# Projections ahead of the scores, and stacks copied from SBUF to SBUF, in a windowed attention kernel with its FFN

## The chip, the cores and the metric

One Trainium2 chip, all 8 cores. Each core takes one half (1024 tokens) of one of 4 sequences and shares nothing with the others while it runs. The metric is device time in microseconds (us) of the slowest core. Engines are named as the profile names them: PE (TensorE matmuls), PEld (its weight loads), DVE (VectorE), ACT (ScalarE), POOL (GpSimd), SP (SyncE, here the issuer of nearly all DMAs). SPq is SP's queue of DMA issues.

## What is computed

```python
q = (x @ wq.T + bq).reshape(B, S, H, D)      # B, S, HID = 4, 2048, 256; H = 16 heads, D = 16
k = (x @ wk.T + bk).reshape(B, S, H, D)
v = (x @ wv.T + bv).reshape(B, S, H, D)
loc = jnp.einsum('bnihd,bnjhd->bnihj', qw, kw) * scale      # scores within windows of 128 tokens
scores = scores.at[...].set(loc)                             # all other scores are 0, not -inf
gi = jnp.arange(0, S, S // G)                                # 64 global tokens, one in 32
scores = scores.at[...].add(gsc)                             # plus global with global
out = einsum(softmax(scores), v) @ wo.T + bo
x = layernorm(x + out)
# FFN: xr, xk mix a token with the token before it
r = sigmoid(xr @ W_r.T); out = r * (square(relu(xk @ W_k.T)) @ W_v.T)
x = layernorm(x + out)
```

Since scores outside a window are zero, not absent, each softmax row also takes in the other 1920 tokens: their values enter as one sum per window ("rest"), and global tokens as a correction ("cor"). The FFN needs the token before a core's first one, so each core also computes one row of the other half (the "halo").

## The kernel before

**Tiles and stages.** A core has NW = 8 windows of 128 tokens, in NCH = 4 chunks of 2 windows. The scores need close to float32 precision from bf16 matmuls. So for each chunk c, `unit(2c)` projects q and `unit(2c + 1)` projects k (12 matmuls of 256 columns each, into PSUM banks A and C), and each result is split into three bf16 parts: `first_part` (ACT, from PSUM), `rest_of` (DVE, what is left), `second_part` (ACT), `third_part` (DVE or POOL). The parts of one unit lie in `parts[:, U % 4]`, 128 partitions x 3 x 512. `v_unit(w)` projects v of window w and `v_out` copies it to `va_all`.

**Stacks.** A score matmul contracts over 96 partitions: 6 blocks (rows) of 16 partitions in `stack[c % 3]`, one tile for q and one for k, where row r of q meets row r of k (high x high, high x middle, and so on). Getting from `parts` (128 partitions = 16 head dims x 8 heads) to the stacks (16 head dims per row, heads along the row) is a change of partitions, done by DMA. Before, it goes through DRAM: `store_parts(U)` writes 384 KB to `parts_dram`, and after it has landed `load_stack(U)` issues three loads, of 3, 2 and 1 rows (48, 32 and 16 partitions, 384, 256 and 128 KB), for q and again for k: 1.5 MB written into a chunk's stacks.

**Windows.** `scores(w, g)` (4 heads each, g = 0 to 3, PSUM tile S) is followed by DVE's `maximum`; the maxima, corrected (`negm`), are split and transposed (`max_transposed`), copied by ACT (`maxima_copy`, tile `mT`), and sent by `load_maxima(w)`, two DMAs of 4 KB, into two more rows of the q stack. `scores_T(w, g)` (tile T) waits for that in `m_in`, and gives the transposed scores with the maxima taken off; ACT's `exps` and PE's `times_v` follow, then attention output, norm and FFN.

**What sets the order.** Each engine has its own order, written out by hand. After a prologue, a loop over steps s = 2 to 8 has, on PE, `scores(s)`, `scores_T(s - 1)`, `times_v(s - 1)`, the output of window s - 2, and pieces of the FFN. `unit(4)` and `unit(5)` stand between the scores of window 1, `unit(6)` and `unit(7)` in steps 2 and 3, `v_unit(4)` to `v_unit(7)` between `times_v(0)` and step 4. All DMAs but one are issued by SP and queue behind each other in its order. `halo_qk`, `halo_v` and `v_rest` (the sum over other windows, `vr_sb`) stand before or among the scores of window 0. `vr_sb` goes out to `vrest_dram` and comes back spread over all partitions (`load_vrest`), for POOL's `others(t)`.

Of the kernel before, what the change touches and what calls it, by code (L numbers as in the profile page):

```python
# [46 lines left out]
RUNS = [[(0, 3), (0, 2), (0, 1)], [(0, 3), (1, 2), (2, 1)]]  # L47
# [21 lines left out]
def slot(kind, part):  # L69

    return 2 - part if kind else part


# [6 lines left out]
def build(nc, xT, xoT, x_tok, x_row, xgT, wq, wk, wv, wo, wr, wk2, wv2, bqk, bv, bo, mu_rk, keep, out):  # L80
# [3 lines left out]
    parts_dram = nc.dram_tensor("parts_dram", (NCH, 2, 3, 128, KC * CT), bf16, kind="Internal").ap()  # L84
    cor_dram = nc.dram_tensor("cor_dram", (GOWN, COR), f32, kind="Internal").ap()
# [4 lines left out]
    with ctx:  # L90
# [27 lines left out]
        same_a = sb("same_a", [2 * GOWN, GOWN])  # L118
        same_b = sb("same_b", [2 * GOWN, GOWN])
# [159 lines left out]
        parts_out = [sem(f"parts_out{p}") for p in range(NPARTS)]  # L279
        stack_in = [sem(f"stack_in{p}") for p in range(NCH)]  # L280
        neg_out, neg_in, cor_out, cor_in = sem("neg_out"), sem("neg_in"), sem("cor_out"), sem("cor_in")
# [63 lines left out]
        def _(sp):  # L345
# [6 lines left out]
            sp.dma_start(bv_row[:, :], bv.partition_broadcast(128)).then_inc(bv_in, 16)  # L352
            sp.dma_start(xo_sb, xoT).then_inc(xo_in, 16)
            for c in range(2, NCH):
                sp.dma_start(x_sb[:, c, :, :], xT[c]).then_inc(x_in[c], 16)

# [24 lines left out]
            sp.dma_start(bo_row[:, :], bo.partition_broadcast(128)).then_inc(row_in, 16)  # L381
            sp.dma_start(h_x[:, :], x_row).then_inc(row_in, 16)
            sp.dma_start(keep_sb[:, :], keep).then_inc(row_in, 16)
            sp.dma_start(mu[:, :, :], mu_rk).then_inc(ffn_in, 16)
# [15 lines left out]
            store_parts(0)  # L400
            store_parts(1)
            sp.dma_start(W["o"][:, :, :], wo).then_inc(wo_in, 16)
            load_stack(0)
            load_stack(1)

            sp.wait_ge(g_max, 1)
            for g in range(KC):
                sp.dma_start(cor_dram[:, NV + HB * g:NV + HB * (g + 1)], g_neg[GOWN * g:GOWN * (g + 1), :]).then_inc(neg_out, 16)
            store_parts(2)
            sp.wait_ge(neg_out, 16 * KC)  # L410
            sp.wait_ge(cor_zero, 1)
            sp.dma_start(cor[0:WIN:GAP, :, NV:COR], cor_dram[:, NV:COR].rearrange("(w r) f -> r w f", r=GPW)
                         ).then_inc(neg_in, 16)
            load_stack(2)
            store_parts(3)
            load_maxima(0)
            sp.dma_start(xt_sb[:, :, :], x_tok[:, 0:XW, :]).then_inc(xt_in[0], 16)

            sp.wait_ge(g_row, 1)
            sp.dma_start(cor_dram[:, 0:NV], g_out[:, :]).then_inc(cor_out, 16)  # L420
            sp.wait_ge(vr_done, 2)
            sp.dma_start(vrest_dram, vr_sb[:, :]).then_inc(vr_out, 16)
            load_stack(3)
# [28 lines left out]
        def _(pe):  # L452
# [19 lines left out]
            def unit(U):  # L472
# [21 lines left out]
            def v_unit(w):  # L494
# [95 lines left out]
            def halo_values():  # L590
# [3 lines left out]
                pe.wait_ge(va_done, 6)  # L594
# [11 lines left out]
            def halo_column():  # L606
# [3 lines left out]

                pe.wait_ge(rest_done, KC * 2 * NCH)
# [4 lines left out]
            def scores(w, g):  # L616
                c, j = divmod(w, CW)
                if j == 0 and g == 0:
                    pe.wait_ge(stack_in[c], 16 * 2 * len(RUNS[0]))
# [57 lines left out]
            def gate(w):  # L677
# [4 lines left out]
                if w == 0:  # L682
                    pe.wait_ge(va_done, NW)
# [33 lines left out]
            def x1_transposed(w):  # L717
                pe.wait_ge(x1_done, w + 1)

                if w == 0:  # L720
                    pe.wait_ge(rest_done, KC * (2 * NCH - 1))
# [46 lines left out]
            global_scores()  # L768
            v_unit(0)
            v_unit(1)  # L770
            pe.wait_ge(wv_in, 16)
            project(V[0:GLOB, 0:HID], lambda kc: xg_sb[:, kc, :], lambda kc: W["v"][:, kc, :]).then_inc(g_vp, 1)
            v_unit(2)
            v_unit(3)
            halo_qk()
            halo_v()


            scores(0, 0)
            scores(0, 1)  # L780
            global_transposed()
            scores(0, 2)
            global_numerators()
            scores(0, 3)
            v_rest()
            max_transposed(0)

            unit(4)
            scores(1, 0)
            scores(1, 1)  # L790
            unit(5)
# [4 lines left out]
            scores_T(0, 1)  # L796
            scores_T(0, 2)
            scores_T(0, 3)
            max_transposed(1)
            v_unit(4)  # L800
            times_v(0, 0)
            times_v(0, 1)
            v_unit(5)
            times_v(0, 2)
            times_v(0, 3)
            for s in range(2, NW + 1):
# [24 lines left out]
                if s == 2:  # L831
                    halo_values()
                    unit(6)
                elif s == 3:
                    unit(7)
# [842 lines left out]
```

## Time and profile before

| | us |
|---|---|
| median of 3 runs | 147.54 |
| lowest, highest | 145.33, 148.81 |
| span of the profiled execution, slowest core (core 3) | 144.0 |
| spans of its 8 cores | 135.6 to 144.0 |
| PE busy in the span | 115.2 (80%) |
| DVE, POOL, ACT busy | 97.7 (68%), 76.3 (53%), 65.1 (45%) |

The span is from the first to the last instruction of a core in one profiled execution; it is a little less than the time of a run. Busy shares are averages over stages that have different limits, so the prediction goes by single waits. An engine's idle time counts only where the others then wait for it.

### The profile page before, as it was taken

To read this page: it belongs to the slowest core of one execution; us is meant where nothing else is said; L and a number is where in the kernel's file an instruction comes from. 1 tells how busy PE (TensorE), PEld (TensorE's weight loads), DVE (VectorE), ACT (ScalarE), POOL (GpSimd) and SP (SyncE) were. 2 spreads that over 40 slices of the span, in tenths; PEclk is the share of its full clock that TensorE was granted. 3 is DMA by queue.
4 is the path that set the end of the run, shared out by engine and by line. 5 is a ranking of instruction groups with operands and counts; after the bars stand their busy time and mean duration, and the time that the engine had idled before them with its cause. 6 is when DMAs were issued, how large, how long until landed. Compare 5 with 4: busy or idle time off the path is not lost.

```text
span 144.0 us, 2917 instructions; the slowest of 8 cores (135.6 to 144.0 us)
## 1 busy us (share of the span) xinstructions
PE 115.2 (80%) x997; PEld 90.7 (63%) x997; DVE 97.7 (68%) x215; ACT 65.1 (45%) x158; POOL 76.3 (53%) x167
## 2 busy tenths in 40 slices
PE   6799787059998619999977999926999999898940
PEld 4599466046396418986946978715868775676820
DVE  6858999244748506825978997523688847877982
ACT  3368507101029303245871745810665859182460
POOL 7926492800302206823486585752197859875282
PEclk9999999755589955559998699996899999999998
DMA  4979969949308948935982038992000010101113
GB/s 146 194 186 328 255 178 178 196 108 189 123 8 140 206 109 278 291 120 121 187 170 78 0 110 152 187 163 92 5 5 0 6 38 0 43 0 36 39 36 109
DMA packets 9521, 17.30 MB, mean 120 GB/s; under 512 B 1913, under 2 KB 6562, under 8 KB 8738
## 3 DMA queue, kind: packets, MB, share of 16 engines
q1 hardware_dynamic: 9362, 16.85, 49.1%
q10 hardware_dynamic: 144, 0.26, 0.5%
q8 instruction: 8, 0.13, 0.4%
q14 instruction: 7, 0.06, 0.2%
HBM read 12.76 MB, written 4.24 MB: 118 GB/s over the span
## 4 chain that ended last, share of the span: by engine, by line
DMA 37%; PE 25%; DVE 15%; SPq 9%; issue 5%; ACT 4%; POOL 2%; POOLq 0%; DVEq 0%
DMA stack0k<-parts_dram 12%; DMA parts_dram<-parts 8%; DMA stack1k<-parts_dram 6%; DMA stack2k<-parts_dram 6%; PE S L630 5%; DMA w_v<-wv 5%; SPq L376 4%; PE A L457 3%; PE V L457 2%; DVE rest L1271 2%; PE B L738 2%; PE A L468 2%; PE C L457 2%; SPq L390 2%; PE T L647 1%
## 5 line engine op out<-in xcount | busy, mean ns | idle before, releaser
L1134 DVE TENSOR_REDUCE smax<-S 128x4 f32<-128x512 f32 x32 | 21.0, 686 | 23.4 <-PE S L630 23.2
L944 ACT ACTIVATE pT<-T 128x512 f32<-128x512 f32 x32 | 17.7, 590 | 3.9 <-PE T L647 3.9
L630 PE MATMUL S<-stack0k,stack0q 96*128 96x128 bf16 x64 | 6.9, 258 | 9.5 <-DMA stack0k<-parts_dram 9.5
L1584 POOL CAST m_parts<-negm 128x16 bf16<-128x16 f32 x8 | 1.6, 196 | 23.7 <-DVE negm L1357 23.5
L630 PEld LDWEIGHTS S<-stack0k,stack0q 96*128 96x128 bf16 x64 | 5.0, 115 | 11.2 <-DMA stack0k<-parts_dram 10.2
L659 PE MATMUL V<-pT,va_all 128*32 128x128 f32 x256 | 10.8, 282 | 0.0
L1513 POOL TENSOR_TENSOR ve<-mv,eps 128x1 f32<-128x1 f32 x16 | 3.7, 234 | 13.4 <-DVE mv L1313 11.5
L1523 POOL TENSOR_TENSOR rs<-ve,minus_half 128x1 f32<-128x1 f32 x16 | 9.2, 574 | 1.3
L457 PE MATMUL B<-w_o,attT 128*128 128x256 f32 x32 | 8.9, 400 | 0.3
L1058 ACT ACTIVATE av<-V 128x512 f32<-128x512 f32 x8 | 4.8, 598 | 9.1 <-PE V L659 9.1
L1569 POOL TENSOR_TENSOR x_bo<-xt_sb,bo_row 128x256 f32<-128x256 f32 x8 | 6.0, 747 | 5.4 <-DMA xt_sb<-x_tok 5.4
L659 PEld LDWEIGHTS V<-pT,va_all 128*32 128x32 f32 x256 | 6.4, 111 | 3.8 <-issue 2.7
L457 PE MATMUL A<-rest,w_k 128*128 128x256 f32 (+1 forms) x40 | 8.1, 345 | 0.7 <-DVE rest L1271 0.7
L1547 POOL TENSOR_TENSOR t_rest<-vrest,e_zero 128x272 f32<-128x272 f32 x8 | 5.6, 700 | 5.2 <-DMA vrest<-vrest_dram 5.2
L457 PEld LDWEIGHTS A<-rest,w_k 128*128 128x128 f32 x40 | 6.4, 190 | 2.0 <-DVE rest L1271 1.3
L630 PE MATMUL S<-stack1k,stack1q 96*128 96x128 bf16 x32 | 3.5, 266 | 4.5 <-DMA stack1k<-parts_dram 4.5
L647 PE MATMUL T<-stack0q,stack0k 98*128 98x128 bf16 x64 | 6.4, 243 | 0.8 <-ACT pT L944 0.7
L1553 POOL TENSOR_TENSOR other<-t_rest,t_cor 128x272 f32<-128x272 f32 x8 | 6.6, 830 | 0.6
L457 PEld LDWEIGHTS B<-w_o,attT 128*128 128x128 f32 x32 | 5.4, 189 | 2.5 <-issue 2.0
L457 PE MATMUL C<-w_r,xr 128*128 128x256 f32 x20 | 6.4, 451 | 0.1
L1307 DVE TENSOR_TENSOR y<-B,x_bo 128x256 f32<-128x256 f32 x8 | 3.3, 417 | 4.6 <-PE B L457 4.6
L972 ACT ACTIVATE rest<-A 128x512 f32<-128x512 f32 (+1 forms) x5 | 2.6, 512 | 8.2 <-PE A L457 8.2
(230 smaller groups left out, 339.0 us busy)
## 6 DMA issues: line engine op xcount, KB each, us to landing
parts_dram<-parts SPq DMA_DIRECT2D x8, 384.0 KB, 4.3
x1T<-xoT SPq DMA_DIRECT2D x1, 1024.0 KB, 10.6
xt_sb<-x_tok SPq DMA_DIRECT2D x2, 512.0 KB, 7.4
out<-parts SPq DMA_DIRECT2D x8, 128.0 KB, 1.7
vrest<-vrest_dram SPq DMA_DIRECT2D x1, 816.0 KB, 6.8
x_sb<-xT SPq DMA_DIRECT2D x3, 256.0 KB, 10.5
stack0q<-parts_dram SPq DMA_DIRECT2D x2, 384.0 KB, 5.6
stack0k<-parts_dram SPq DMA_DIRECT2D x2, 384.0 KB, 7.7
```

Source lines behind the costliest of these rows:

```text
L376: sp.dma_start(stack[c % NSTACK][kind][HEAD * row:HEAD * (row + n), :, :].rearrange("p h t -> p (h t)"), parts_dram[c, kind, s:s + n].rear ...
L457: last = mm(dst, lhs(kc), rhs(kc), start=(kc == 0), stop=(kc == KC - 1))
L630: last = mm(S[:, g % 2, WIN * i:WIN * (i + 1)], q[0:SROWS, h, tok], k[0:SROWS, h, tok], start=True, stop=True)
L647: last = mm(T[:, g % 2, WIN * i:WIN * (i + 1)], k[0:TROWS, h, tok], q[0:TROWS, h, tok], start=True, stop=True)
L659: last = mm(V[32 * i:32 * (i + 1), WIN * g:WIN * (g + 1)], va_all[:, w, VW * h:VW * h + 32], pT[:, w % 2, h, :], start=True, stop=True)
L944: fn(pT[:, t % 2, GH * n:GH * (n + 1), :], T[:, n % 2, :].rearrange("p (h q) -> p h q", h=GH), ACT.Exp, scale=SCALE).then_inc(exp_done, 1)
L1058: fn(av[:, :], V[:, :], ACT.Copy).then_inc(av_sb, 1)
L1134: v.tensor_reduce(smax[:, w % 2, GH * n:GH * (n + 1)], S[:, n % 2, :].rearrange("p (h k) -> p h k", h=GH), AX.X, ALU.max, negate=True).the ...
L1523: scale = g_.tensor_tensor(rs[:, p, :], ve[:, p, :], minus_half[:, :], ALU.pow)
L1547: chain.link(g_.tensor_tensor(t_rest[:, :].rearrange(h3, h=HEADS), vrest[:, t, :].rearrange(h3, h=HEADS), ez, ALU.mult))
L1553: g_.tensor_tensor(other[:, p, :], t_rest[:, :], t_cor[:, :], ALU.add).then_inc(other_done, 1)
L1569: g_.tensor_tensor(x_bo[:, w % 2, :], xt_sb[:, w % XW, :], bo_row[:, :], ALU.add).then_inc(x_bo_done, 1)
```

## The change

1. `parts_dram` is gone. `load_stack(c)` now copies from `parts` straight to the stack, SBUF to SBUF, one DMA per row: 16 partitions x 8 KB written from 128 partitions x 1 KB, 128 KB each, 12 for a chunk (6 rows of q, 6 of k). They are issued part by part: the three rows that hold the high part as soon as `first_part` is done, then two with the middle part, then one. Two parts of `parts` are no longer swapped for k (`slot` is gone); the row numbers are in `STACK_ROWS`.
2. `parts[U % 4]` is free for unit U + 4 only once stack U // 2 has landed (`stack_in`), where it was the store.
3. On SP the stack of chunk 0 goes ahead of `xo` (1 MB, the other half), `W["o"]` and the rows; the stacks of chunks 1 and 2 and then `xt_sb` go ahead of `load_maxima(0)`; chunk 3 goes between `load_maxima(2)` and `load_maxima(3)`.
4. PE: `unit(4)` and `unit(5)` come ahead of the scores of window 0, `unit(6)`, `unit(7)` and `v_unit(4)` to `v_unit(7)` between the scores of windows 0 and 1. v projections use other banks. `halo_qk` moves behind them, `halo_v` and `v_rest` into `scores_T(0)`. The other engines' parts move along.
5. `cor` is filled by direct copies (no `cor_dram`), for which `xgT` lists the tokens in another order; the mask `same` is made from `hmask` (no `same_a`, `same_b`).

```diff
-RUNS = [[(0, 3), (0, 2), (0, 1)], [(0, 3), (1, 2), (2, 1)]]
+STACK_ROWS = [[(0, 3, 5), (1, 4), (2,)], [(2, 4, 5), (1, 3), (0,)]]
...
-            def store_parts(U):
-                c, kind = divmod(U, 2)
-                sp.wait_ge(parts_done[kind], c + 1)
-                sp.dma_start(parts_dram[c, kind].rearrange("s p t -> p s t"), parts[:, U % NPARTS, :, :]
-                             ).then_inc(parts_out[U % NPARTS], 16)
-
-            def load_stack(U):
-                c, kind = divmod(U, 2)
-
-                sp.wait_ge(parts_out[U % NPARTS], 16 * (U // NPARTS + 1))
+            def load_stack(c):
+
                 if c >= NSTACK:
                     sp.wait_ge(t_mm, NG * CW * (c - NSTACK + 1))
-                row = 0
-                for s, n in RUNS[kind]:
-                    sp.dma_start(stack[c % NSTACK][kind][HEAD * row:HEAD * (row + n), :, :].rearrange("p h t -> p (h t)"),
-                                 parts_dram[c, kind, s:s + n].rearrange("s (d h) t -> (s d) (h t)", d=HEAD)
-                                 ).then_inc(stack_in[c], 16)
-                    row += n
+                for part in range(3):
+                    for kind in range(2):
+                        U = 2 * c + kind
+                        if part == 0:
+                            sp.wait_ge(part1, KC * (U + 1))
+                        elif part == 1:
+                            sp.wait_ge(part2, U + 1)
+                        else:
+                            sp.wait_ge(parts_done[kind], c + 1)
+                        for row in STACK_ROWS[kind][part]:
+                            sp.dma_start(stack[c % NSTACK][kind][HEAD * row:HEAD * (row + 1), :, :].rearrange("p h t -> p (h t)"),
+                                         parts[:, U % NPARTS, part, :]).then_inc(stack_in[c][kind], 16)
...
-                upto(act, parts_out[p], 16 * (U // NPARTS))
+                if U >= NPARTS:
+                    act.wait_ge(stack_in[(U - NPARTS) // 2][kind], 16 * NSLOT)
...
+            load_stack(0)
+            sp.dma_start(xo_sb, xoT).then_inc(xo_in, 16)
             sp.dma_start(W["o"][:, :, :], wo).then_inc(wo_in, 16)
...
             load_stack(1)
...
             load_stack(2)
-            store_parts(3)
+            sp.dma_start(xt_sb[:, :, :], x_tok[:, 0:XW, :]).then_inc(xt_in[0], 16)
             load_maxima(0)
...
-            for c in range(2, NCH):
-                store_parts(2 * c)
-                store_parts(2 * c + 1)
-                load_maxima(2 * c - 2)
-                load_stack(2 * c)
-                load_stack(2 * c + 1)
-                load_maxima(2 * c - 1)
+            load_maxima(2)
+            load_stack(3)
+            for w in range(3, 2 * NCH - 2):
+                load_maxima(w)
```

SP's queue from the second stack to the first maxima, before (`parts_dram<-parts` is a store, `stack0q<-mT` the maxima of window 0, `xt_sb` a bulk load that only POOL needs):

```order
L376 DMA stack1q<-parts_dram 48x4096
L376 DMA stack1q<-parts_dram 32x4096
L376 DMA stack1q<-parts_dram 16x4096
L365 DMA parts_dram<-parts 128x3x512
L390 DMA stack0q<-mT 1x16x128 x2
L417 DMA xt_sb<-x_tok 128x1024
L420 DMA cor_dram<-g_out 32x272
L422 DMA vrest_dram<-vr_sb 8x272
L376 DMA stack1k<-parts_dram 48x4096
```

The same place after the change:

```order
L366 DMA stack1q<-parts 16x8x512
L366 DMA stack1k<-parts 16x8x512
L366 DMA stack2q<-parts 16x8x512 x3
L366 DMA stack2k<-parts 16x8x512 x3
L366 DMA stack2q<-parts 16x8x512 x2
L366 DMA stack2k<-parts 16x8x512 x2
L366 DMA stack2q<-parts 16x8x512
L366 DMA stack2k<-parts 16x8x512
L398 DMA xt_sb<-x_tok 128x1024
L374 DMA stack0q<-mT 1x16x128 x2
L402 DMA cor<-g_out 4x8x272
L404 DMA vrest_dram<-vr_sb 8x272
```

Before, the maxima of window 0 stood ahead of the k stack of chunk 1; now both tiles of chunks 1 and 2 stand ahead of them, and `xt_sb` too.

ACT around the maxima of window 0, before (`parts<-A` and `parts<-C` are first parts, `parts<-rest` second parts, `mT<-S` is `maxima_copy`):

```order
L885 ACTIVATE xh<-x_sb 128x512 x2
L938 ACTIVATE pT<-T 64x512
L951 ACTIVATE mT<-S 32x128
L898 ACTIVATE parts<-A,b_col 128x256 x2
L898 ACTIVATE parts<-C,b_col 128x256 x2
L1047 ACTIVATE e_zero<-m_used 128x16
```

and after:

```order
L859 ACTIVATE parts<-A,b_col 128x256 x2
L859 ACTIVATE parts<-C,b_col 128x256 x2
L865 ACTIVATE parts<-rest 128x512 x2
L898 ACTIVATE pT<-T 64x512
L859 ACTIVATE parts<-A,b_col 128x256 x2
L865 ACTIVATE parts<-rest 128x512
L913 ACTIVATE mT<-S 32x128
L859 ACTIVATE parts<-C,b_col 128x256 x2
```

The first parts of units 4, 5 and 6 now stand ahead of `mT<-S`; that of unit 6 waits for the q stack of chunk 1.

## Rows read from the trace of the kernel before

**Rows 1.** The page, part 4: shares of the chain that ended last, by line
```profile
DMA stack0k<-parts_dram 12%; DMA parts_dram<-parts 8%; DMA stack1k<-parts_dram 6%; DMA stack2k<-parts_dram 6%; PE S L630 5%; DMA w_v<-wv 5%; SPq L376 4%; PE A L457 3%; PE V L457 2%; DVE rest L1271 2%; PE B L738 2%; PE A L468 2%; PE C L457 2
```
**Rows 2.** Waits: engine and line, releaser, us in total, times, longest
```profile
PE S L630 <- DMA stack0k<-parts_dram: 9.5, 2, 5.6
...
PE S L630 <- DMA stack1k<-parts_dram: 4.5, 1, 4.5
...
PE S L630 <- DMA stack2k<-parts_dram: 2.0, 1, 2.0
```
**Rows 3.** Timeline of PE and ACT: start, us, engine, line, op [idle before]
```profile
30.24 1.03 PE L630 MATMUL S<-stack0k,stack0q 96*128 96x128 bf16 x8 [5.60 <-DMA stack0k<-parts_dram]
...
35.31 3.58 PE L457 MATMUL V<-w_v,xrest 128*8 128x256 f32 x8
...
39.15 0.27 ACT L951 ACTIVATE mT<-S 32x128 bf16<-32x128 bf16 x1 [6.25 <-PE S L755]
...
44.17 0.62 PE L647 MATMUL T<-stack0q,stack0k 98*128 98x128 bf16 x8
...
53.46 1.04 PE L630 MATMUL S<-stack1k,stack1q 96*128 96x128 bf16 x8 [4.45 <-DMA stack1k<-parts_dram]
...
56.83 1.06 PE L647 MATMUL T<-stack0q,stack0k 98*128 98x128 bf16 x8
```
**Rows 4.** Timeline of SP's queue: start and us of the issues
```profile
12.79 1.16 SPq L365 DMA_DIRECT2D parts_dram<-parts  x2
...
19.32 1.46 SPq L376 DMA_DIRECT2D stack0q<-parts_dram  x3
...
43.23 1.31 SPq L376 DMA_DIRECT2D stack1k<-parts_dram  x3
```
**Rows 5.** DMA issues from 43.2 to 49: KB each, us to landing
```profile
stack1k<-parts_dram SPq DMA_DIRECT2D x1, 384.0 KB, 7.6
stack1k<-parts_dram SPq DMA_DIRECT2D x1, 256.0 KB, 8.3
stack1k<-parts_dram SPq DMA_DIRECT2D x1, 128.0 KB, 9.3
```
**Rows 6.** DMA issues from 19 to 22.2, the k stack of chunk 0
```profile
stack0k<-parts_dram SPq DMA_DIRECT2D x1, 256.0 KB, 8.0
...
stack0k<-parts_dram SPq DMA_DIRECT2D x1, 128.0 KB, 8.5
```
**Rows 7.** Windows: busy us (count) of each engine, PEclk, DMA share, GB/s
```profile
84.20:85.40 1.20, 1.20 (x20) 0.70 (x18) 1.17 (x2) 0.00 (x0) 1.12 (x2) 1.00 0.94 322
...
21.00:29.20 8.20, 3.35 (x25) 2.81 (x23) 5.07 (x9) 3.10 (x8) 4.65 (x5) 0.86 0.97 195
...
10.80:14.40 3.60, 3.45 (x29) 3.25 (x28) 3.01 (x5) 3.18 (x11) 2.17 (x2) 1.00 0.98 328
0.00:10.80 10.80, 8.80 (x56) 7.31 (x57) 7.51 (x12) 4.92 (x9) 7.13 (x27) 1.00 0.73 175
```
**Rows 8.** Windows of the projections' line L468 alone: PE, PEld, clock, DMA
```profile
44.20:49.00 4.80, 1.93 (x12) 1.54 (x12) 1.00 0.94 189
59.70:62.50 2.80, 2.73 (x12) 2.63 (x12) 0.50 0.52 177
69.80:71.40 1.60, 1.57 (x12) 1.50 (x12) 1.00 1.05 164
80.20:83.30 3.10, 2.43 (x12) 2.13 (x12) 0.79 0.00 0
```
**Rows 9.** DMA issues of the whole span: KB each, median us to landing
```profile
out<-parts SPq DMA_DIRECT2D x8, 128.0 KB, 1.7
...
vrest<-vrest_dram SPq DMA_DIRECT2D x1, 272.0 KB, 4.9
...
stack0q<-mT SPq DMA_DIRECT2D x8, 4.0 KB, 1.9
```

More of the change, by code:

```diff
@@ L44 @@
 COR = NV + HEADS
-RUNS = [[(0, 3), (0, 2), (0, 1)], [(0, 3), (1, 2), (2, 1)]]
+STACK_ROWS = [[(0, 3, 5), (1, 4), (2,)], [(2, 4, 5), (1, 3), (0,)]]
+NSLOT = sum(len(rows) for rows in STACK_ROWS[0])
 SROWS = 6 * HEAD
@@ L618, in scores @@
                 if j == 0 and g == 0:
-                    pe.wait_ge(stack_in[c], 16 * 2 * len(RUNS[0]))
+                    for kind in range(2):
+                        pe.wait_ge(stack_in[c][kind], 16 * NSLOT)
                 if w == 0 and g == 0:
@@ L767, in _ @@
             unit(3)
-            global_scores()
             v_unit(0)
             v_unit(1)
+            global_scores()
             pe.wait_ge(wv_in, 16)
-            project(V[0:GLOB, 0:HID], lambda kc: xg_sb[:, kc, :], lambda kc: W["v"][:, kc, :]).then_inc(g_vp, 1)
+            project(T[0:GLOB, 1, 0:HID], lambda kc: xg_sb[:, kc, :], lambda kc: W["v"][:, kc, :]).then_inc(g_vp, 1)
             v_unit(2)
             v_unit(3)
-            halo_qk()
-            halo_v()
+            unit(4)
+            unit(5)
             scores(0, 0)
             scores(0, 1)
+            v_unit(4)
+            v_unit(5)
+            scores(0, 2)
+            scores(0, 3)
             global_transposed()
-            scores(0, 2)
+            unit(6)
+            max_transposed(0)
             global_numerators()
[L784 to L788, printed above, removed]
+            unit(7)
             scores(1, 0)
+            v_unit(6)
             scores(1, 1)
-            unit(5)
+            v_unit(7)
+            halo_qk()
             scores(1, 2)
@@ L796, in _ @@
             scores_T(0, 1)
+            halo_v()
+            v_rest()
             scores_T(0, 2)
@@ L799, in _ @@
             max_transposed(1)
[L800 to L805, printed above, removed]
+            for g in range(NG):
+                times_v(0, g)
             for s in range(2, NW + 1):
@@ L903, in second_part @@
                 act.wait_ge(rest_done, KC * (U + 1))
-                fn(parts[:, p, slot(kind, 1), :], rest[:, p, :], ACT.Identity).then_inc(part2, 1)
+                fn(parts[:, p, 1, :], rest[:, p, :], ACT.Identity).then_inc(part2, 1)
             high_x(0)
@@ L924, in _ @@
             second_part(3)
+            high_x(2)
             act.wait_ge(g_arg2, 1)
@@ L951, in maxima_copy @@
                 fn(mT[:, w % 2, :], S[0:MPART * HEADS, 0, 0:64].bitcast(bf16), ACT.Copy).then_inc(mT_sb, 1)
+            maxima_copy(0)
+            first_part(7)
+            second_part(7)
+            act.wait_ge(h_proj, 1)
+            for g in range(KC):
+                fn(h_k[:, g, :], T[:, 1, WIN * g:WIN * (g + 1)], ACT.Identity, bias=b_col[:, 1, g:g + 1]).then_inc(h_qk, 1)
+                fn(h_q[:, g:g + 1], T[:, 1, 2 * WIN + g:2 * WIN + g + 1], ACT.Identity, bias=b_col[:, 0, g:g + 1]
+                   ).then_inc(h_qk, 1)
             def x1T_copy(w):
@@ L1440, in _ @@
             g_.memset(m_parts[:], 0.0).then_inc(zeros_done, 1)
-            for tile, value in ((ident, 0.0), (ident_h, 0.0), (same_a, 1.0), (same_b, 1.0), (hmask_c, 1.0), (same, 0.0)):
+            for tile, value in ((ident, 0.0), (ident_h, 0.0), (hmask_c, 1.0), (same, 0.0)):
                 chain.link(g_.memset(tile[:], value))
@@ L1447, in _ @@
                              pattern=[[-1, 128]], channel_multiplier=1).then_inc(pool_const, 1)
-            for tile, first in ((same_a, 0), (same_b, GOWN)):
-                s3 = tile[:, :].rearrange("p (w r) -> p w r", r=GPW)
-                chain.link(g_.affine_select(out=s3, in_=s3, compare_op=ALU.is_ge, fill=0.0, base=-first,
-                                            pattern=[[-GPW, GOWN // GPW], [0, GPW]], channel_multiplier=1))
-                chain.after()
-                chain.link(g_.affine_select(out=s3, in_=s3, compare_op=ALU.is_ge, fill=0.0, base=first + GPW - 1,
-                                            pattern=[[GPW, GOWN // GPW], [0, GPW]], channel_multiplier=-1))
             chain.link(g_.affine_select(out=hmask_c[:, :, :], in_=hmask_c[:, :, :], compare_op=ALU.is_ge, fill=0.0, base=0,
```

229 lines of the change are left out of this document (96 added, 133 removed).

## The prediction

> **What bounds the kernel now.** I read the chain that ended last first, because it says what the end waits for, and not what is busy. Of its time, 12 + 6 + 6% are stack loads and 8% the stores ahead of them [rows 1]; no engine has as much in one place. The list of waits then says what that costs PE: at the first scores of the four chunks it stands idle for 9.5 us (two times, the chunks 0 and 3, which share a stack tile), 4.5 us and 2.0 us, 16.0 us in all, each ended by the landing of a k stack [rows 2]. The first of these, 5.6 us at 30.24, lies ahead of all scores; the other three make 10.4 us [rows 2, 3]. The timeline of SP's queue shows why they are late: the first store is issued at 12.79, the first load only at 19.32, after the store has landed [rows 4], and the last load lands 11 us after that [rows 3].
>
> The DMA engines are the scarce thing while stacks move. During the loads they are busy for 0.97 of the time and yet move only 195 GB/s; during a store alone, and during bulk loads, they move 322 and 328 GB/s at a busy share of 0.94 to 0.98 [rows 7]. Busy engines at six tenths of the rate are held up by something at the stacks' end, and a load of 16 partitions shows it best: the k stack of chunk 1 lands at 7.6, 8.3 and 9.3 us after issues that lie 0.44 apart (1.31 for three), so its 256 KB piece took 1.1 us and its 128 KB piece 1.4 us; for chunk 0 the 128 KB piece took 0.9 [rows 4 to 6]. Half the bytes on half the partitions take about the same time.
>
> **The quantity that decides** is t, the time of one of the new copies (16 partitions, 128 KB, 12 for a chunk). No row shows such a copy. From below: 384 KB stored from all 128 partitions go at 322 GB/s, 0.41 us for each 128 KB, and SP needs 0.44 for an issue as well [rows 4, 7]. From above: 1.4 us, the slowest 16-partition piece. Between them: 195 GB/s over whole loads is 0.67, and the two pieces above average 1.15. Each copy writes only 16 partitions, like the slow pieces, but here 12 follow each other, on different partitions, and an engine that is done with its share goes on to the next copy without waiting for the others. I take 0.75, a little over the whole loads.
>
> The Trainium skill (SBUF — State Buffer, section "Door 1: The DMA port swizzle") says that a DMA's bandwidth depends on how many of 16 SBUF ports its partitions reach, and gives 104 GB/s for partitions 0..15. By that rule a copy would take an estimated 1.26 us, and the run near 160 us by the sum below; it is the case (a) of the rivals. The rows stand on both sides of it, with pieces of 0.9 and of 1.4 us.
>
> **The change, part by part.** I work out M, the time at which the maxima of window 0 have landed so that `scores_T(0, 0)` can start (44.17 before [rows 3]), and then what follows it.
>
> *Up to M.* SP's queue is in order, so M is the sum of what stands ahead. (1) Ahead of the first copies: four x chunks, three weights, `bv_row` and `xg_sb`, 1.95 MB at 175 GB/s [rows 7]: 11 us; the 1 MB of `xo` no longer stands there. The first parts are ready by then. (2) Three chunks, 36 copies: 36t = 27. The stores, their landing and SP's wait for it are gone. (3) `xo`, `wo` and `bo`, 1.44 MB at 328 GB/s [rows 7]: 4.4. (4) `xt_sb`, 0.52 MB at the same rate: 1.6. (5) The maxima themselves: 1.9 [rows 9]. M = 18.9 + 36t = 45.9, 1.7 later than before. The stack of chunk 0 lands near 21 and lets scores start at about 25, once `unit(4)` and `unit(5)` are through (below), against 30.24: that gain is lost again, as the copies of chunks 1 and 2 now stand ahead of the maxima. ACT is held too: `maxima_copy(0)` and the exps are queued behind `first_part(6)` and `first_part(7)`, which wait for stack 1 (M − 13 or so), so this costs nothing while stack 2 lies behind it.
>
> *Compute alone* gives a lower bound for M. PE was through with its prologue at 30.24 − 5.60 = 24.6 [rows 3]; `unit(4)` and `unit(5)` (1.6 us each at the high clock [rows 8]) take the place of `halo_qk` and `halo_v`, about as long. So scores at 25, then 8.9 us from the first scores to `maxima_copy` as before (30.24 to 39.15 [rows 3]), some 4 us of remainders and copies of units 4 and 5 now queued on DVE, ACT and POOL ahead of the maxima (an estimate), and 3 for issue and landing: 41. PE's projections of units 6 and 7 and of windows 4 to 7 fit into the idle time up to M.
>
> *After M*, before: 144.0 − 44.2 = 99.8 us. Off it come the three later stack waits, 10.4, and the projections on PE's path, 1.9 + 2.7 + 1.6 + 2.4 = 8.6 [rows 8]. On it come `halo_v` and `v_rest`, 8 matmuls that with `halo_v`'s took 3.6 us at the low clock [rows 3], here about 2.8 with the wait for DVE's `h_v` between them; and a new wait. `vr_sb` is now finished only at about M + 4.3. Its way out takes 0.45 and 1.7 (taken from the 128 KB stores of `out`), its way back 4.9 [rows 9], so it is back at M + 11.4, and the maxima of window 1 are issued behind it. PE reaches `scores_T(1, 0)` 3.4 us into step 2 (53.46 to 56.83 [rows 3]), which is M + 8.9: a stall of 2.5. With nothing to hide it, the whole trip of 7 us would be paid. Sum: 99.8 − 10.4 − 8.6 + 2.8 + 2.5 = 86.1.
>
> *Chunk 3.* Its 12 copies follow 1.6 MB of `vrest` and weights (done near M + 17) and stand ahead of the maxima of window 3, needed about M + 27.5. They land near M + 18 + 12t, 27: no stall at 0.75, but 12t − 9 (about) at a larger t.
>
> The smaller masks and the direct `cor` copies lie beside the first loads and ahead of M's other terms: nothing, or 0.7 us if g_neg were waited for.
>
> **Sum.** 45.9 + 86.1 = 132.0 against 144.0 in the profiled execution, 12 less. The median of the runs is 147.54, 3.5 over that span; with the same 3.5, 135.5, say 136 us.
>
> **The rivals.** (a) *The copies are as slow as the 16-partition pieces, and the maxima stand behind them.* The end is 18.9 + 36t + 86.1 + (12t − 9): it passes 144.0 at t = 1.0, and costs 48 us for each us of t beyond. At t = 1.2 M is 62 and the run 144.0 + 9.5 + 3.5 = 157. For it: both pieces' mean of 1.15, and the low rate of all loads onto few partitions [rows 5 to 7]. Against it: the pieces were measured by their last landing, when no copy followed to fill in, and over whole loads 128 KB took 0.67. (b) *The copies overlap well*, t under 0.6, as for the store. Then compute sets M, 41, and the run takes 41 + 86.1 + 3.5 = 130.6. For it: the SBUF source needs no DRAM round trip; against it: the stacks' end was the slow one. (c) *The halves cancel*, t from 0.93 to 1.06: the wait moves from the stacks to the maxima, and the run is within 2%, 145 to 150. This is also the case in which the projections are not really ahead, since units 6 and 7 wait for stack 1 to free `parts`.
>
> **How the numbers follow.** Forecast (t from 0.6 to 0.93) 0.46, its own range 131 to 144; (b) 0.20; (c) 0.14; (a) 0.20. Two per cent is about what a measurement of this kernel can tell from no change. So faster 0.66, same 0.14, slower 0.20. The range reaches down to 128 (b with some 2 us less work) and up to 152, into (a) as far as t = 1.1; what lies beyond holds less than 2 in 10.
>
> **What would show it.** In the profile after: the copies of chunk 0 should land by 22 and the waits of `S` for stacks all but vanish; the largest wait of PE should be `T` for the DMA `stack0q<-mT`, ended near 46; 12 copies should take 9 us; `scores_T(1, 0)` should wait some 2.5 us for its maxima, behind `vrest`. From M to the end 86 us. Wrong would be: M set by compute; copies of 1.1 us or more with M near 60; a long stall of step 4 on the maxima of window 3; or a trip of `vrest` that holds POOL's `others(0)` for long.

## The result, and the profile after

| | before | after |
|---|---|---|
| median of 4 runs each, on one chip | 147.62 us | 152.27 us |
| lowest, highest | 145.33, 148.81 | 151.57, 153.51 |
| ratio after / before, 95% interval | | 1.046 [1.040, 1.052] |
| span of the profiled execution, slowest core | 144.0 (core 3) | 151.8 (core 5) |
| HBM read, written | 12.76, 4.24 MB | 6.43, 1.06 MB |

The change does what its diff says, more than halves the HBM traffic, and costs 4.6%. Some runs of every kernel fall in a slower state, so the ratios are taken from the fast runs alone and need not be the quotients of the medians, which take in all runs. Each time given below without a core is from core 5. `scores_T(0, 0)` is called T0 from here on; it started at 44.17 before [rows 3].

The page after, part 3 (the DMA queue: packets, MB, share of 16 engines' span) and part 4 (the chain that ended last, by engine and by line), which answers to [rows 1]:

```profile
q1 hardware_dynamic: 11814, 13.67, 49.5%
HBM read 6.43 MB, written 1.06 MB: 49 GB/s over the span
PE 32%; DMA 23%; DVE 17%; SPq 12%; ACT 6%; issue 6%; POOL 2%; POOLq 0%; DVEq 0%; ACTq 0%
SPq L366 10%; DMA stack1q<-parts 8%; PE A L432 5%; DMA stack0k<-parts 5%; PE V L432 4%; DMA x_sb<-xT 4%; DVE smax L1097 3%; PE B L432 3%; DMA stack1q<-mT 3%; PE T L614 3%; PE A L443 3%; PE C L443 3%; DMA stack0q<-mT 2%; PE T L432 2%; PE V L
```

The stores are gone from the chain, but the new copies are in it three times: 10% for issuing them (L366), 8% and 5% for their landing. The waits of PE and ACT (us in total, times, longest), answering to [rows 2]:

```profile
ACT parts L859 <- DMA stack1q<-parts: 10.4, 1, 10.4
PE S L597 <- ACT mT L913: 8.1, 1, 8.1
PE T L614 <- DMA stack0q<-mT: 2.1, 1, 2.1
PE T L614 <- DMA stack1q<-mT: 1.4, 1, 1.4
PE V L432 <- DVE h_v L1349: 0.5, 1, 0.5
```

No `S` waits for a stack any more. In their place ACT waits 10.4 us for a copy, and PE behind it 8.1 us for ACT. SP's queue shows the copies (start and us of the issues), answering to [rows 4]:

```profile
26.86 1.86 SPq L366 DMA_DIRECT2D stack1q<-parts  x3
33.63 0.58 SPq L366 DMA_DIRECT2D stack1q<-parts  x1
34.26 0.58 SPq L366 DMA_DIRECT2D stack1k<-parts  x1
41.78 0.73 SPq L366 DMA_DIRECT2D stack2k<-parts  x1
48.33 1.20 SPq L374 DMA_DIRECT2D stack0q<-mT  x2
```

and the landings of three groups of issues (ns min/median/max of an issue, first and last start; under it us from issue to landing), with the maxima as the last (KB each, median us to landing):

```profile
L366 SPq DMA_DIRECT2D stack1q<-parts x6: 577/583/606, 26.9 to 33.6; - x6
DMA to landing us min/median/max: 5.8/7.9/11.9
...
L366 SPq DMA_DIRECT2D stack2k<-parts x6: 582/583/733, 36.8 to 41.8; - x6
DMA to landing us min/median/max: 10.1/12.0/14.1
...
stack0q<-mT SPq DMA_DIRECT2D x2, 4.0 KB, 7.8
```

The first copy of stack 1 landed at 26.9 + 5.8 = 32.7, the last of its query half at 33.6 + 11.9 = 45.5, which is when ACT resumes (45.66), and the last of stack 2 at 41.8 + 14.1 = 55.9: 23 copies in 23.2 us, 1.01 each. The measurement of copies alone, below, gives 1.09; I reckon with 1.04, as the expectations do. The maxima of window 0, issued at 48.33, landed near 56 behind all of them. The copies of chunk 0 landed by 27.3 (20.0 + 7.3), where the prediction looked for 22.

Timeline of ACT and PE around it (start, us, engine, line, op, idle before), answering to [rows 3]:

```profile
45.66 0.84 ACT L859 ACTIVATE parts<-A,b_col 128x256 bf16<-128x256 f32 x2 [10.45 <-DMA stack1q<-parts]
48.05 0.25 ACT L913 ACTIVATE mT<-S 32x128 bf16<-32x128 bf16 x1
48.45 0.58 PE L597 MATMUL S<-stack0k,stack0q 96*128 96x128 bf16 x4 [8.06 <-ACT mT L913]
57.92 1.03 PE L614 MATMUL T<-stack0q,stack0k 98*128 98x128 bf16 x8
58.75 2.02 PE L432 MATMUL V<-w_v,x1T 128*128 128x256 f32 x4
61.28 3.58 PE L432 MATMUL V<-w_v,xrest 128*8 128x256 f32 x8 [0.52 <-DVE h_v L1349]
71.67 0.94 PE L614 MATMUL T<-stack0q,stack0k 98*128 98x128 bf16 x8 [2.07 <-DMA stack0q<-mT]
```

The time is lost ahead of T0 (57.92 for 44.17, 13.7 us later) and won back only in part: T0 to the end takes 93.9 us for 99.8. The same by stage (us, busy time of each engine with counts, PEclk, DMA share, GB/s), core 5: from 20 to T0, from there to the first scores of chunk 2, to those of chunk 3, and to the end.

```profile
20.00:57.90 37.90, 24.66 (x187) 21.20 (x185) 20.75 (x44) 10.96 (x26) 12.70 (x13) 0.78 1.04 155
57.90:87.30 29.40, 24.82 (x228) 16.21 (x227) 15.97 (x42) 11.44 (x32) 11.13 (x28) 0.76 0.52 112
87.30:107.60 20.30, 18.36 (x179) 13.38 (x176) 12.74 (x30) 10.35 (x26) 11.73 (x27) 0.83 0.13 15
107.60:151.80 44.20, 36.63 (x320) 27.95 (x316) 33.77 (x84) 24.17 (x55) 30.76 (x72) 0.98 0.11 37
```

The wait for `stack1q<-mT`, 1.4 us, is that of `scores_T(3, 0)` and lies in the third row:

```profile
91.49 0.62 PE L614 MATMUL T<-stack1q,stack1k 98*128 98x128 bf16 x8 [1.40 <-DMA stack1q<-mT]
```

The DMA engines are busy all through the first row and move 155 GB/s: what was read in [rows 7] for the loads, at a still lower rate.

### The profile page after: what moved, and what is told of

Its sections match the earlier page's. It is cut to its first block, busy times and chain, and to the rows that moved or that the text cites. A ratio compares the mean times of both kernels' runs of the same rounds, so it can differ in the third digit from the quotient of the medians.

```text
span 151.8 us, 2926 instructions; the slowest of 8 cores (140.1 to 151.8 us)
## 1 busy us (share of the span) xinstructions
PE 120.4 (79%) x997; PEld 92.8 (61%) x997; DVE 94.9 (62%) x215; ACT 65.8 (43%) x158; POOL 74.7 (49%) x161
## 3 DMA queue, kind: packets, MB, share of 16 engines
q1 hardware_dynamic: 11814, 13.67, 49.5%
HBM read 6.43 MB, written 1.06 MB: 49 GB/s over the span
## 4 chain that ended last, share of the span: by engine, by line
PE 32%; DMA 23%; DVE 17%; SPq 12%; ACT 6%; issue 6%; POOL 2%; POOLq 0%; DVEq 0%; ACTq 0%
SPq L366 10%; DMA stack1q<-parts 8%; PE A L432 5%; DMA stack0k<-parts 5%; PE V L432 4%; DMA x_sb<-xT 4%; DVE smax L1097 3%; PE B L432 3%; DMA stack1q<-mT 3%; PE T L614 3%; PE A L443 3%; PE C L443 3%; DMA stack0q<-mT 2%; PE T L432 2%; PE V L626 2%
## 5 line engine op out<-in xcount | busy, mean ns | idle before, releaser
L597 PE MATMUL S<-stack0k,stack0q 96*128 96x128 bf16 x64 | 6.4, 242 | 11.4 <-ACT mT L913 8.1
L1077 DVE SCALAR_TENSOR_TENSOR rest<-A,b_col,parts 128x256 f32<-128x256 f32 x8 | 3.5, 477 | 14.1 <-ACT parts L859 14.1
L626 PE MATMUL V<-pT,va_all 128*32 128x128 f32 x256 | 11.9, 306 | 0.1
L432 PE MATMUL B<-w_o,attT 128*128 128x256 f32 x32 | 10.6, 462 | 0.2
L432 PE MATMUL A<-rest,w_k 128*128 128x256 f32 (+1 forms) x40 | 8.7, 361 | 0.8 <-DVE rest L1241 0.7
L859 ACT ACTIVATE parts<-A,b_col 128x256 bf16<-128x256 f32 x8 | 3.4, 475 | 12.8 <-DMA stack1q<-parts 10.4
L1435 POOL TENSOR_TENSOR parts<-rest,parts 128x512 bf16<-128x512 f32 x3 | 4.0, 1318 | 9.3 <-ACT parts L865 9.3
L1241 DVE SCALAR_TENSOR_TENSOR rest<-step_x,mu,x1T 128x256 f32<-128x256 f32 (+1 forms) x10 | 6.5, 685 | 2.9 <-POOL step_x L1564 2.6
L432 PEld LDWEIGHTS B<-w_o,attT 128*128 128x128 f32 x32 | 6.4, 223 | 3.0 <-issue 2.3
L614 PEld LDWEIGHTS T<-stack0q,stack0k 98*128 98x128 bf16 x64 | 4.8, 113 | 4.6 <-DMA stack0q<-mT 2.2
```

What stands on the lines that cost most here:

```text
L432: last = mm(dst, lhs(kc), rhs(kc), start=(kc == 0), stop=(kc == KC - 1))
L597: last = mm(S[:, g % 2, WIN * i:WIN * (i + 1)], q[0:SROWS, h, tok], k[0:SROWS, h, tok], start=True, stop=True)
L614: last = mm(T[:, g % 2, WIN * i:WIN * (i + 1)], k[0:TROWS, h, tok], q[0:TROWS, h, tok], start=True, stop=True)
L626: last = mm(V[32 * i:32 * (i + 1), WIN * g:WIN * (g + 1)], va_all[:, w, VW * h:VW * h + 32], pT[:, w % 2, h, :], start=True, stop=True)
L1241: last = v.scalar_tensor_tensor(mixed[:, kc, 0:WIN * n], step_x[:, kc, 0:WIN * n], mu[:, which, kc:kc + 1], x1T[:, kc, WIN * first:WIN * ( ...
```

## The experiments

My theory: a copy onto 16 neighbouring partitions takes 1.04 us, and everything behind the 36 of them is late. Rivals: it is an order of SP's queue that can be mended, or ACT's wait, or the cost lies in the number of pieces or in contention.

### Which of two chains sets T0

**x1_sp**: SP's queue only.

```diff
-            load_stack(2)
-            sp.dma_start(xt_sb...)
             load_maxima(0)
+            sp.dma_start(xt_sb...)
+            load_stack(2)
```

> The changed kernel, with one thing moved on SP: the maxima of window 0 and xt_sb now stand ahead of the copies of stack 2 instead of behind them. Theory Q (the maxima queue behind 24 copies, and that alone sets the start of scores_T(0)): they are issued at about 48.3 and land 1.9 later, scores_T(0) starts near 51 instead of 57.9, the run takes 146. Theory W (ACT's in-order wait for stack 1 ahead of maxima_copy(0), then PE's work queued behind scores(1,0), sets it): scores_T(0) stays at 57 to 58, the run at 152. If both end nearly together, at most 1 to 2 us are won.

**x2_late**: SP as changed; the work on units 6 and 7 (their parts wait for stack 1 to free a buffer) and windows 6 and 7 goes behind T0, on every engine.

```diff
-            v_unit(6)
             scores(1, 1)
-            v_unit(7)
 ...
+                if s == 2:
+                    v_unit(6)
+                    v_unit(7)
 ...  ACT: first_part and second_part of 6 and 7 behind the exps of window 0
```

> The changed kernel, with SP's order kept, but all that waits for stack 1 to free parts moved behind scores_T(0) on ACT, DVE, POOL and PE (first, second and third parts of units 6 and 7, v_unit(6) and v_unit(7)). Theory W: maxima_copy(0) runs near 38 instead of 48 and scores_T(0) follows it, 10 us earlier, the run near 142. Theory Q: the maxima still land behind stack 2 at about 56, scores_T(0) at 56 to 57, the run 150 to 152.

**x3_both**: both edits.

> Both moves together: the maxima of window 0 ahead of stack 2, and the parts of units 6 and 7 behind scores_T(0). If queue and ACT's wait end nearly together in the changed kernel, only this one gains: the maxima then land right behind stack 1, near 45, scores_T(0) starts near 46 against 57.9, and with 1 to 2 us of moved work given back the run takes 141 to 143. If neither is the cause it stays at 152.

| | T0, over the cores | ratio to before, interval |
|---|---|---|
| the changed kernel | 49.0 to 57.9 | 1.046 [1.040, 1.052] |
| x1_sp | 51.1 to 55.4 | 1.046 [1.036, 1.056] |
| x2_late | 53.8 to 57.0 | 1.070 [1.051, 1.089] |
| x3_both | 42.2 to 46.4 | 1.011 [0.993, 1.029] |

Neither alone gains; together they bring T0 back near where it was before (42.0 to 44.2 over the cores). Two chains end at T0 almost together, the maxima behind stack 2, and ACT's wait for stack 1: with the first mended T0 starts at 51.1 to 55.4, with the second at 53.8 to 57.0. x2_late is even slower than the changed kernel: what it moved behind T0 has to be done there, and from T0 to the end it takes 97.2 us (core 4) for 93.9. With ACT's wait taken away, PE waits for the queue instead (x2_late, core 4):

```profile
56.86 1.01 PE L614 MATMUL T<-stack0q,stack0k 98*128 98x128 bf16 x8 [10.31 <-DMA stack0q<-mT]
```

With the queue mended, ACT still waits 8.3 us for stack 1, and what T0 gains (3.7 us at the median core) is given back at `scores_T(1, 0)`, whose maxima now stand behind stack 2 and the `vrest` trip (x1_sp, core 7):

```profile
ACT parts L859 <- DMA stack1q<-parts: 8.3, 1, 8.3
...
PE T L614 <- DMA stack0q<-mT: 5.2, 1, 5.2
```

**x4_max1**: x3_both, and `load_maxima(1)` ahead of the wait for the `vrest` store (`sp.wait_ge(vr_out, 16)`).

> The run with both repairs (maxima(0) ahead of stack 2, and units 6 and 7 behind scores_T(0)), and on SyncE the load of the maxima of window 1 ahead of the wait for the vrest store. Theory (scores_T(1,0) waits 1.6 to 6.5 us only because its maxima stand behind that store): the wait goes, about 3 us are gained, ratio to the kernel before 0.985 to 0.995. Rival (what stands in front of scores_T(1,0) is stack 2's copies on the same DMA queue): the wait stays at 2 us or more, ratio about 1.01.

142.70 us against 144.28, ratio 0.992 [0.989, 0.996]. In x3_both `scores_T(1, 0)` waited 1.6 to 6.5 us; here it waits 0.8 at most, and T0 starts at 41.8 to 46.8. The theory held. Three repairs of order bring the change from 4.6% slower to 0.8% faster, with copies as slow as before.

### The price of a copy

**b1_direct**: the kernel before with direct copies alone (six per unit, as the changed kernel's, from when all parts of a unit are ready; store and load through DRAM gone).

```diff
-            store_parts(0)
-            store_parts(1)
-            sp.dma_start(W["o"]...)
             load_stack(0)
             load_stack(1)
+            sp.dma_start(W["o"]...)
```

> The kernel before with one part of the change alone: each stack filled by 6 direct copies of 128 KB at about the place where its store stood (for chunk 1 where its loads stood), no parts_dram, all other orders as before. With 1.04 us for a copy, as the changed kernel shows: stack 0 lands near 30 as before (the copies replace store, landing and load), stack 1 near 50.5 against 53.5, and the waits of 2.0 and 3.9 us at chunks 2 and 3 vanish: 147.6 less about 9, 138 to 141. Rival: direct copies are a loss in themselves, since 12 copies of 1.04 us take longer than the loads (8.3 to 9): no faster than 147.

143.94 us against 144.83, ratio 0.993 [0.987, 1.000]: next to nothing for a removed trip through DRAM, where I had expected about 9 us. b3_inter, below, differs from it in one slice expression and is 6.5% faster than the kernel before, so it is the price of the copies that holds b1_direct back.

**m_copies**: SP alone, blocks of twelve 128 KB transfers.

> No part of the layer: SyncE alone issues blocks of twelve 128 KB transfers, each block after the one before has landed (the output is zeros). Theory (the target's 16 partitions set the price): a block of twelve SBUF-to-SBUF copies of 128 partitions onto 16, in the rows that the changed kernel uses, lands about 12.5 us after its first issue (1.04 us each, as in the changed kernel); twelve onto the same 16 partitions 14 us or more; twelve whose rows are spread in turn over the partitions less, down to the issue rate of 0.6 us each (about 9 us with the landing); twelve copies of 128 partitions onto the same 128 partitions, same bytes and same 1 KB pieces, also about 9 us. Rival (a copy's price is its pieces or its source, not its target): all four blocks take the same 12 to 13 us. Second rival (the 1.04 us is contention with other traffic): all four take about 9 us, the issue rate.

Issues (ns min/median/max, first and last start) and landings of six blocks, in this order: copies onto the changed kernel's rows; all onto one row; onto rows far apart in turn; from 128 partitions to the same 128; loads from DRAM onto the changed kernel's rows; and the kernel before's two times three loads, onto 48, 32 and 16 partitions (384, 256 and 128 KB).

```profile
L111 SPq DMA_DIRECT2D dst<-src x12: 578/583/701, 11.6 to 18.6; - x12
DMA to landing us min/median/max: 3.5/5.9/8.5
...
L111 SPq DMA_DIRECT2D dst<-src x12: 547/583/586, 27.1 to 33.9; - x12
DMA to landing us min/median/max: 3.4/7.3/10.7
...
L111 SPq DMA_DIRECT2D dst<-src x12: 547/583/588, 44.7 to 51.5; - x12
DMA to landing us min/median/max: 3.4/5.9/8.1
...
L115 SPq DMA_DIRECT2D dst<-src x12: 523/586/587, 59.6 to 66.5; - x12
DMA to landing us min/median/max: 2.1/2.1/2.1
...
L119 SPq DMA_DIRECT2D dst<-dram x12: 347/417/419, 68.6 to 73.6; - x12
DMA to landing us min/median/max: 3.2/6.5/9.6
...
L125 SPq DMA_DIRECT2D dst<-dram x6: 303/418/421, 83.2 to 85.4; - x6
DMA to landing us min/median/max: 4.9/7.0/8.9
```

From the first landing to the last are 11 copies: (18.6 + 8.5) − (11.6 + 3.5) = 12.0, 1.09 each, with the changed kernel's rows; 14.1, 1.28 each, onto one row; 11.5, 1.05 each, onto rows in turn; 6.9, 0.63 each, and no queue at all, onto 128 partitions: the rate of the issues. In the last block 1152 KB land between the first transfer and the last, (85.4 + 8.9) − (83.2 + 4.9) = 6.2 us, 0.69 for each 128 KB; the whole block, less the 2.1 that a landing takes at least, gives 0.75, where the same account gives 1.04 for the DRAM loads onto 16 partitions. So the target sets the price, not the pieces, not other traffic (there is none), and not the source (DRAM loads onto 16 partitions: 1.04). Both rivals fell, and so did two of my own numbers. The first block took 15.5 us from first issue to last landing for the 12.5 I expected. And rows in turn were to go at the issue rate: other rows save 0.19 to 0.23 us a copy against one row (1.28), but the order of the rows hardly matters (1.05 for 1.09), so a following copy fills in little.

**s1_spread**: the changed kernel, each unit's six copies as eight onto 96 partitions.

```diff
-    sp.dma_start(stack[...][kind][HEAD * row:HEAD * (row + 1), :, :]..., parts[:, U % NPARTS, part, :])
+    sp.dma_start(stack[...][kind][0:SROWS, :, :]...[:, 512 * n:512 * (n + 1)], parts[0:SROWS, U % NPARTS, part, :])
```

> The changed kernel, with each unit's six copies of 128 partitions onto 16 replaced by eight of 96 partitions onto the same 96 partitions: the same 768 KB in the same 768 pieces of 1 KB per unit, but to targets spread over 96 partitions (the stacks then hold other rows than the scores need, so the numbers that come out are others). Theory (t is set by 16-partition targets): the queue is bound by its issues, 16 of about 0.55 us per stack instead of 12 copies of 1.04 us; stack 1 lands near 36, stack 2 near 46, the maxima of window 0 near 47 instead of 56; scores_T(0) starts at 44 to 48 on most cores instead of 54 to 58, ACT's wait for stack 1 of 10.4 us is under 3, and the time falls from 152 to about 143. Rival (the price lies in pieces or bytes): scores_T(0) stays at 54 to 58 and the time at 149 to 154.

148.36 us, ratio 1.034 [1.026, 1.041]; its stacks hold other rows than the scores need, so only its time counts. ACT's wait for stack 1 fell from 10.4 to 4.1 us (core 5; 3.3 to 6.4 over the cores), less than I expected, and T0 came only to 50.1 to 54.1: 32 issues of 0.62 us for stacks 1 and 2 are 20 us of SP's time, nearly what 24 slow copies took. I had priced an issue at 0.55.

```profile
ACT parts L859 <- DMA stack1q<-parts: 4.1, 1, 4.1
```

**s2_inter**: the changed kernel, copies of the same number and size, with the stack's rows interleaved.

```diff
-    sp.dma_start(stack[c % NSTACK][kind][HEAD * row:HEAD * (row + 1), :, :].rearrange(...), parts[...])
+    sp.dma_start(stack[c % NSTACK][kind][row:SROWS:6, :, :].rearrange(...), parts[...])
```

> The changed kernel with one thing altered: the rows of a stack lie interleaved (row r of feature d on partition 6*d + r instead of 16*r + d), in the query and the key stack alike, so the scores are the same and each copy, as large and of as many pieces as before, goes to 16 partitions spread over 96 instead of 16 neighbours. Theory (the 1.04 us of a copy is set by 16 neighbouring target partitions): copies land at the issue rate of 0.62 us, stack 1 lands near 37, stack 2 near 45, the maxima of window 0 near 50; scores_T(0) starts at 44 to 49 on most cores instead of 54 to 58, and the time is 141 to 146 instead of 152 (ratio to the kernel before 0.98 to 1.01). Rival (any 16 targets take 1.04 us, since 16 partitions have to take 8 KB each): as the changed kernel, ratio 1.04 to 1.05.

142.92 us against 145.04, ratio 0.985 [0.979, 0.992], from 1.046. One slice expression takes off 6%. Its copies of stack 1 (core 7; five of the six of its key half) keep pace with their issues, and ACT waits for no copy:

```profile
L366 SPq DMA_DIRECT2D stack1k<-parts x5: 582/583/589, 31.1 to 34.8; - x5
DMA to landing us min/median/max: 2.3/2.4/2.4
...
q1 hardware_dynamic: 11814, 13.67, 33.0%
```

The same packets and bytes hold the queue for 33.0% of a shorter span instead of 49.5%. T0 starts at 44.2 to 51.8, on four cores (44.9 to 51.8) without any wait for its maxima.

### What the other parts of the change are worth, and a better version

**b2_order**: b1_direct with copies issued part by part and the second key stack right behind `load_maxima(0)`. **x5_inter**, **b3_inter**: x4_max1 and b1_direct with the slice of s2_inter. **b4_inter**: b2_order with that slice, and `load_maxima(1)` ahead of the waits for stores. **b5_dram**: the kernel before, DRAM trip kept, six loads a unit with that slice.

> The kernel before with direct copies, each copied as soon as its part is ready, and the key stack of the second 256 tokens copied right behind the maxima of window 0 instead of behind the residual, global and vrest transfers. Theory (b1 gained little because its copies stood late in SyncE's program): scores(0,0) starts at about 26 instead of 28 to 30 and the wait ahead of scores(2,0) falls from 3 to 4 us to about 1; ratio to the kernel before 0.96 to 0.98. Rival (what is gained at the stacks is given back at the next wait in the chain, as at x1_transposed, which waits 3 us for ScalarE in b1): ratio about 0.99.

> The version with the three repairs of order (maxima(0) ahead of stack 2, units 6 and 7 behind scores_T(0), maxima(1) ahead of the wait for the vrest store) and interleaved stack rows. Theory: its remaining delays that come from copies (scores(0,0) at 24 to 28, the time of chunk 3's stack) shrink by 3 to 5 us, ratio to the kernel before 0.96 to 0.98. Rival (no wait for a copy is left to shorten on PE): as without the interleaving, 0.99.

> The kernel before with direct copies alone (b1) and interleaved stack rows. Theory: scores(0,0) starts at 25 to 27 instead of 28 to 30 and the wait ahead of scores(2,0) falls from 3 to 4 us to about 1, ratio 0.96 to 0.98. Rival (16 targets cost the same wherever they lie): 0.99.

> The kernel before with direct copies issued part by part, the second key stack right behind the maxima of window 0, the maxima of window 1 ahead of the waits for the global and vrest stores, and interleaved rows. Theory: scores_T(1,0) no longer waits 3 to 6 us for its maxima as in b2, scores(0,0) starts near 25: ratio 0.95 to 0.97. Rival (the time given back at the next latency chain): 0.98 to 0.99.

> The kernel before with its trip through DRAM kept (parts stored, then loaded), but each of a unit's six rows loaded by a transfer of its own onto 16 interleaved partitions (row r of feature d on partition 6*d + r) instead of three loads onto 48, 32 and 16 neighbouring ones: 12 issues per stack instead of 6, the same bytes. Theory (the gain of b3 over b1, 8.5 us, is the placing of the 16 targets, and the trip through DRAM costs little of its own): ratio to the kernel before 0.94 to 0.96, near b3. Rival (the direct copies are needed for it, since the store and a landing of 2 us more stand ahead of each stack): ratio 0.97 to 0.99.

| | median, us | before beside it | ratio, interval |
|---|---|---|---|
| b2_order | 144.85 | 144.28 | no difference shown |
| x5_inter | 140.03 | 145.04 | 0.968 [0.962, 0.974] |
| b3_inter | 135.48 | 145.04 | 0.935 [0.928, 0.942] |
| b4_inter | 137.72 | 145.04 | 0.951 [0.945, 0.958] |
| b5_dram | 139.90 | 145.27 | 0.973 [0.946, 1.001] |

b2_order missed (`x1_transposed`, which its forecast names, is PE's transpose of a window's normed rows for the FFN): in it `scores(2, 0)` comes at 43.4 to 49.8, but `scores_T(1, 0)` then waits 3.4 to 6.6 us for its maxima, which stand behind the moved copies on SP. b3_inter beat what I expected, and is the best version: 6.5% faster than the kernel before. b4's order, better on paper, is slower than b3's, and its waits on core 6 name a likely place: PE stands at the transpose of the third window's maxima for POOL, which was held by the `vrest` that now lands later than PE comes by (read from this trace, not tried by a run).

```profile
PE S L752 <- POOL m_parts L1583: 6.3, 1, 6.3
...
POOL t_rest L1544 <- DMA vrest<-vrest_dram: 5.8, 1, 5.8
```

b5_dram's best estimate lies halfway, and its interval takes in no change as well as 0.946: that the placing alone gains is likely, its share next to the direct copies stays open.

s2_inter and b3_inter have the same fast copies and differ in the rest of the change: copies issued part by part, the orders of SP and of the engines (points 3 and 4), and point 5. Core 1 of each, from 20 to T0, to the first scores of chunk 2, of chunk 3, and to the end; s2_inter first:

```profile
20.00:44.90 24.90, 20.45 (x172) 18.80 (x170) 16.58 (x37) 9.28 (x23) 9.89 (x11) 0.79 0.66 197
44.90:71.90 27.00, 21.68 (x229) 14.79 (x229) 15.91 (x42) 11.42 (x32) 11.13 (x28) 0.87 0.42 132
71.90:88.50 16.60, 15.77 (x178) 11.65 (x174) 12.56 (x30) 10.20 (x26) 11.71 (x26) 1.00 0.03 4
```

```profile
20.00:36.20 16.20, 14.70 (x135) 10.82 (x136) 14.02 (x29) 5.70 (x16) 6.37 (x9) 0.89 0.36 98
36.20:60.00 23.80, 20.20 (x252) 15.90 (x251) 17.07 (x43) 14.43 (x41) 12.64 (x29) 1.00 0.65 203
60.00:79.90 19.90, 17.20 (x195) 13.24 (x188) 16.41 (x35) 10.21 (x27) 13.34 (x28) 1.00 0.29 82
```

Up to T0 the order with the projections ahead costs 8.7 us: PE is busy for 5.75 us more (20.45 for 14.70) and idle for 3 more. Behind it, it gives back 3.3 in the third row, and in the second, where `halo_v`, `v_rest` and the wait for the late maxima now stand, it takes 3.2 more on balance. With fast copies too, the reordering loses: 142.92 against 135.48 us, on one chip.

## Why the prediction was wrong

The forecast was 136 us and faster. By the time taken rival (a) came in; by the copy's price, t = 1.04, it was the case of (c). The profiled execution was to take 132.0 and took 151.8, 19.8 more: 12.0 up to T0 and 7.8 behind it.

- **The price of a copy, "I take 0.75, a little over the whole loads": the step that failed.** It was 1.04, so M grew by 0.29 × 36 = 10.4; the prediction's own M = 18.9 + 36t gives 56.3, and T0 started at 57.9. That these lie so close is partly luck: the copies began at 12.6 for 11, and the 1.9 for the maxima was not paid, as they waited in the queue with what stood ahead. The reason for 0.75, that an engine done with its share goes on to the next copy, was tried in m_copies: rows in turn take 1.05, and all onto one row 1.28. The whole loads go at 0.67, and the last block of m_copies at 0.69 to 0.75, with most of their bytes on 48 and 32 partitions. The row nearest to the new copy was the 16-partition piece, mean 1.15 [rows 5, 6]; I let a mean over other shapes outweigh it.
- The Trainium skill's rule (SBUF — State Buffer, "Door 1: The DMA port swizzle") gave an estimated 1.26 for partitions 0..15. The block onto one row measured 1.28: the trace agrees; with other rows in between the price was lower, 1.05 to 1.09. The same rule, worked out for 16 partitions six apart, has them on 13 or 14 of its 16 ports, with two partitions on a port at most instead of four; s2_inter and its landings of 2.3 us agree.
- **"This costs nothing while stack 2 lies behind it" failed too.** ACT came free at 45.6, 12.3 ahead of T0, about the M − 13 of the prediction; but mT, the scores of window 1, two windows' projections and `halo_qk` stand between that and T0 on in-order engines. There was next to no slack (x1, x2, x3). So the largest wait of PE was `S` for ACT's mT, not `T` for the maxima as foretold.
- **Right:** the waits of `S` for stacks all but vanished (0.9 us on one core); SP's order put the maxima behind stack 2.
- **The bound from compute alone, T0 near 41, was too low** for this order. On the four cores of s2_inter whose T0 waits for no maxima it starts at 44.9 to 51.8: the projections of windows 4 to 7 and of units 6 and 7 had been put at nothing, as filling idle time. In x5_inter, which has units 6 and 7 behind T0 and neither wait, it starts at 40.1 to 44.7.
- **Behind T0**, 93.9 against 86.1. `halo_v` and `v_rest` took 6.1 (58.75 to 64.80) instead of 2.8: [rows 3] had 3.6 us for the 8 matmuls of `v_rest` alone, and I had put `halo_v` into the same figure, 3.3 short. The wait of `scores_T(1, 0)` was 2.1 for 2.5: right. The stall in chunk 3 was 1.4, where 12t − 9 gives 3.5 and the forecast had none. Chunk 2's stretch, in which that stall lies, took 20.3 us at a granted clock of 0.83, and 16.6 at 1.00 for the same work in s2_inter, 3.7 less; without the stall 2.3 are left, about what PE was busy longer (18.4 for 15.8). Together 3.3 − 0.4 + 1.4 + 2.3 = 6.6 of 7.8; the other 1.2 stay open.
- **Rival (a)** by its own formula gives 149.4 us at t = 1.04; the runs took 152.3. So its break-even, t = 1.0, was too high: with 48 us for each us of t, a span of 151.8 at 1.04 puts it near 0.88 (an estimate), and (c), within 2% up to 1.06, misses by the same terms.

## What to carry to other kernels

Price a transfer by the row with the same target partitions, before any mean over other shapes; and if a block of partitions can be laid out with a stride, spread it: the order of rows in a contraction is free as long as both operands share it. A wait that ends early is free only if what is queued behind it, on every in-order engine, also fits in. When two chains end together, mending one shows nothing, so mend both before dropping either.

## What was not expected of the hardware

- A copy of 128 KB onto 16 neighbouring partitions holds the queue for 1.05 to 1.28 us (m_copies); onto 16 partitions six apart it lands 2.3 us after its issue (s2_inter, stack 1) and the queue keeps pace with one each 0.62 us.
- SP takes 0.58 us for the issue of such an SBUF-to-SBUF copy and 0.42 for the load of the same target from DRAM (m_copies); with spread targets the issues are the bound.
- A copy that follows onto other partitions fills in only a little while one with 16 neighbouring targets runs: 1.09 us each in the kernel's order and 1.05 with rows far apart, for 1.28 all onto one row.
- The mean granted clock of the cores was 0.84 to 0.90 in the changed kernel and 0.88 to 0.98 in b3_inter: `v_rest`'s 8 matmuls took 3.58 us in the changed kernel on core 5 and 1.89 in s2_inter on core 7, at the two levels of 1.2 and 2.4 GHz. How much of b3's lead comes by way of the clock was not told apart.
